# Drain of a two-layer cross-attention kernel: the last block's norm moved into the other block's attention, its maximum added by a matmul, and two statistics exchanging PSUM banks

## The edit

In the step of the last block (`tn is None`) the squares of `c0` are taken into the spare half of `x_raw`, summed by two fp32 matmuls into psA's bank 0, and the deviation and the normal of that block are made between the two halves of the other block's normalisation. In the drain the layer-1 score of block 7 takes its maximum from a second matmul with `select`, from `nmx` directly, in place of the two copies into `qs`. The first drain step has another order on TensorE, ScalarE and VectorE. In every step layer 0's variance goes to psF's bank 1 and layer 1's mean to bank 0, and the waits that guard the two banks move with them.

```diff
+        last_n0, last_sq = x_raw[:, 0], x_raw[:, 1]
+
+        def deviation_bank(l, tail):
+
+            return psA[:, 0, :] if tail and l == 0 else psF[:, 1, :]
+
+        def normalised(l, tail):
+            return last_n0 if tail and l == 0 else n[l][:]
...
-                if ty is not None:
+                if tx is not None and ty is not None:
                     spread_maximum(ty)
...
-                if l == 0 and ty is not None:
-                    wait(pe, dev_step[0], ty.count(2, 1))
-                elif l == 0:
+                if l == 0 and ty is None:
                     pe.wait_ge(kt_lo_ready, 2 * KC)
-                elif tx is not None:
+                elif l == 1 and tx is not None:
...
+            def scores_pair(l, t, p, tail=False):
 
                 if p == 0:
                     wait(pe, stacked[l], t.count(16 * N_STACK, 16 * N_STACK))
                     if t.half == 0:
                         wait(pe, ks_loaded[l], 16 * N_KEYS * t.batch() + 16 * N_KEYS)
-                    if l == 1:
+                    if l == 1 and not tail:
                         wait(pe, nmx_loaded, t.count(32, 32))
                 if p >= 2:
                     wait(pe, pr_ready[l], t.count(PAIRS, p - 1))
                 out = psS[:, p % 2, :]
-                last = pe.matmul(out, ks[l][:, p, :], qs[:, p // PPC, p % PPC, :], start=True, stop=l == 1 and t.half > 0)
+                if tail:
+                    pe.matmul(out, ks[l][0:Q_MAX, p, :], qs[0:Q_MAX, p // PPC, p % PPC, :], start=True, stop=False)
+                    if p == 0:
+                        wait(pe, nm_ready[1], t.count(1, 1))
+                    last = pe.matmul(out, select[0:H, p, :], nmx[0:H, :], start=False, stop=True)
+                else:
+                    last = pe.matmul(out, ks[l][:, p, :], qs[:, p // PPC, p % PPC, :], start=True, stop=l == 1 and t.half > 0)
                 if l == 0:
                     if p == 0:
                         wait(pe, nm_ready[0], t.count(1, 1))
                     last = pe.matmul(out, select[:, p, :], nm0[:], start=False, stop=True)
-                elif t.half == 0:
+                elif t.half == 0 and not tail:
                     last = pe.matmul(out[:, 0:KEYS], select[:, p, :], nm1[:, 0:KEYS], start=False, stop=True)
...
+                if l == 1 and tx is not None and tn is None:
+                    wait(pe, sq_ready[0], tx.count(1, 1))
+                    for m in range(KC):
+                        last = pe.matmul(deviation_bank(0, True), f(ones[:]), last_sq[:, m, :], start=m == 0, stop=m == KC - 1)
+                    last.then_inc(var_ready[0], 1)
+
                 if (l == 0 or tx is None) and tv is not None:
                     wait(pe, dev_step[1], tv.count(2, 1))
+                elif l == 0 and ty is not None:
+                    wait(pe, dev_step[0], ty.count(2, 1))
...
-                    w2(to, 0, 0, FG // 2, ty, tv)
-                    wait(pe, sqsum_ready[0], ty.count(1, 1))
-                    wait(pe, att_ready[1], tv.count(KC, KC))
-                    statistic(psF[:, 0, :], sqsum[:], var_ready[0])
-                    w2(to, 0, FG // 2, FG, ty, tv)
-                    wait(pe, zsum_ready, tv.count(1, 1))
-                    statistic(psF[:, 1, :], zsum[:], mean_ready)
-                    w2(to, 1, 0, FG - SUB, ty, tv)
+                    w2(to, 0, 0, FG, ty, tv)
+                    w2(to, 1, 0, 2, ty, tv)
                     for m in range(KC):
                         q1(ty, m, None)
-                    wait(pe, sqsum_ready[1], tv.count(1, 1))
-                    statistic(psF[:, 1, :], zsum[:], var_ready[1])
+                    wait(pe, att_ready[1], tv.count(KC, KC))
+                    wait(pe, zsum_ready, tv.count(1, 1))
+                    statistic(psF[:, 0, :], zsum[:], mean_ready)
                     for i in range(SUB):
+                        if i == SUB - 1:
+                            wait(pe, sqsum_ready[1], tv.count(1, 1))
+                            statistic(psF[:, 1, :], zsum[:], var_ready[1])
                         scores_max(1, ty, i)
-                        w2(to, 1, FG - SUB + i, FG - SUB + i + 1, ty, tv)
+                        w2(to, 1, 2 + i, 3 + i, ty, tv)
                     turn_max(1, ty, None, ty)
+                    w2(to, 1, 2 + SUB, FG, ty, tv)
                     attention(1, ty, None, None, ty, tv, to)
                     for g in range(FG):
                         w1(tv, g, None, ty)
-                        if g == FG - 3:
+                        if g == FG - 4:
                             wait(pe, zsum_ready, ty.count(1, 1))
-                            statistic(psF[:, 1, :], zsum[:], mean_ready)
+                            statistic(psF[:, 0, :], zsum[:], mean_ready)
...
+                        wait(pe, refined[1], tv.count(2 * KC, 2 * KC - 1))
+                    statistic(psF[:, 1, :], sqsum[:], var_ready[0])
                 if to is not None:
                     w2(to, 0, most, FG, ty, tv)
                 if tv is not None:
+                    wait(pe, att_ready[1], tv.count(KC, KC))
                     wait(pe, zsum_ready, tv.count(1, 1))
-                    statistic(psF[:, 1, :], zsum[:], mean_ready)
+                    statistic(psF[:, 0, :], zsum[:], mean_ready)
                 if tx.half == 0:
                     wait(pe, kb_ready[0], KB * tx.batch() + KC)
                 for i in range(SUB):
                     if i == SUB - 1 and tv is not None:
+                        wait(pe, dev_step[0], ty.count(2, 1))
                         wait(pe, sqsum_ready[1], tv.count(1, 1))
                         statistic(psF[:, 1, :], zsum[:], var_ready[1])
...
             def step(tn, tx, ty, tv, to):
                 first = tx is not None and ty is None
-                if ty is not None:
+                if tx is not None and ty is not None:
                     deviation(0, ty)
-                    if tx is None:
-                        normal_hi(0, ty)
+                elif ty is not None:
+                    normal_hi(0, ty, True)
+                    queries(1, ty)
                 if tv is not None:
                     if ty is not None:
 
                         wait(act, c1_ready, tv.count(KC, KC))
                         if to is not None:
                             wait(act, h_lo_ready, to.count(FG, FG))
-                        wait(act, sqsum_ready[0], ty.count(1, 1))
+                        if tx is not None:
+                            wait(act, sqsum_ready[0], ty.count(1, 1))
                         act.activation(sq[:], att[:], ACT.Square).then_inc(sq_ready[1], 1)
                     else:
                         act.preload_act_table_set("natural_log_exp_and_others")
-                    if tx is None and ty is not None:
-                        queries(1, ty)
                     if tx is not None:
                         normal_hi(0, ty)
                     deviation(1, tv)
@@ -1006,10 +1029,9 @@
                     if ty is not None:
                         for p in range(PAIRS):
                             exponential(1, ty, p, tx)
-                            if p == PPC - 1:
+                            if p == PPC + 1:
                                 normal_hi(1, tv)
-                            if p == PPC + 1:
-                                reciprocals(1, ty, 0, tx)
+                        reciprocals(1, ty, 0, tx)
                         reciprocals(1, ty, 1, tx)
...
+                    if p == PPC + 1 and tn is None:
+                        wait(act, c0_copied, tx.count(KC, KC))
+                        act.activation(last_sq, c0[:], ACT.Square).then_inc(sq_ready[0], 1)
                     if p == PPC + 1 and ty is not None:
                         reciprocals(1, ty, 0, tx)
-                wait(act, c0_copied, tx.count(KC, KC))
-                if tv is not None:
-                    wait(act, h_lo_ready, tv.count(FG, FG))
-                elif ty is not None:
-                    wait(act, sqsum_ready[0], ty.count(1, 1))
-                act.activation(sq[:], c0[:], ACT.Square).then_inc(sq_ready[0], 1)
+                if tn is None:
+                    deviation(0, tx, True)
+                else:
+                    wait(act, c0_copied, tx.count(KC, KC))
+                    if tv is not None:
+                        wait(act, h_lo_ready, tv.count(FG, FG))
+                    elif ty is not None:
+                        wait(act, sqsum_ready[0], ty.count(1, 1))
+                    act.activation(sq[:], c0[:], ACT.Square).then_inc(sq_ready[0], 1)
...
             def centre_1(t):
                 wait(dve, mean_ready, t.count(1, 1))
                 dve.wait_ge(zsum_ready, t.count(1, 1))
                 for m in range(KC):
-                    dve.scalar_tensor_tensor(att[:, m, :], att[:, m, :], cbe[:, m:m + 1], psF[:, 1, :], ALU.add, ALU.subtract).then_inc(c1_ready, 1)
```

(84 more changed lines are left out.)

## What the kernel has to compute

```python
# layer 0
score = einsum('bhqd,bhkd->bhqk', heads(x @ Wq.T + bq), heads(ctx @ Wk.T + bk)) * scale
attn = softmax(where(mask, -inf, score))
x = layernorm(x + (attn @ heads(ctx @ Wv.T + bv)) @ Wo.T + bo) * gamma + beta
# layer 1
scores = einsum('bhqd,bhkd->bhqk', Q_, K_) / D_HEAD ** 0.5     # causal
h = layernorm(softmax(scores) @ V_ + x) * ln_g + ln_b
out = gelu(h @ W1.T + b1) @ W2.T + b2 + h                      # D_FF = 1024
```

## Where the time went without the edit

| | before |
|---|---|
| median of 3 runs | 556.31 us |
| profiled execution, its own time | 556.26 us |
| span of its trace | 554.4 us |
| TensorE matmul busy | 499.2 us (90%) |
| VectorE / ScalarE / GpSimd busy | 331.0 / 303.0 / 202.1 us |
| TensorE's share of the chain that ended last | 78% |
| mean granted clock | 0.951 |

### Profiler output for the unedited kernel

How to read it: one execution, slowest core, us unless ns; L and a number is a source line. 1 busy time by engine, 2 the same in 40 slices (tenths; PEclk the granted TensorE clock), 3 DMA queues, 4 the chain that set the end, 5 groups by cost and what they waited for, 6 DMA issues and landing times.

```text
span 554.4 us, 7017 instructions
## 1 busy us (share of the span) xinstructions
PE 499.2 (90%) x2256; PEld 330.1 (60%) x2256; DVE 331.0 (60%) x460; ACT 303.0 (55%) x461; POOL 202.1 (36%) x160
## 2 busy tenths in 40 slices
PE   1997688695899999999999999999999998968997
PEld 1663644352466667766666667676667674515776
DVE  2533754648574877488748774786578655744310
ACT  1226215253588358735883587448844884336680
POOL 5130400034036333661273327611843154003652
PEclk9999688697899999999999999999999998978999
DMA  8770042506040525042504350334033310230011
GB/s 268 232 193 0 1 100 69 128 4 154 1 114 4 116 93 124 8 111 83 114 4 101 104 116 14 90 102 101 15 76 90 90 28 1 61 94 1 0 40 38
DMA packets 38385, 42.70 MB, mean 77 GB/s; under 512 B 17747, under 2 KB 21205, under 8 KB 38358
## 3 DMA queue, kind: packets, MB, share of 16 engines
q1 hardware_dynamic: 36100, 41.82, 29.4%
q10 hardware_dynamic: 2258, 0.54, 0.5%
HBM read 11.67 MB, written 5.24 MB: 31 GB/s over the span
## 4 chain that ended last, share of the span: by engine, by line
PE 78%; DVE 8%; ACT 4%; SPq 3%; DMA 3%; issue 3%; POOL 1%; ACTq 0%; DVEq 0%
PE psP L457 9%; PE psP L458 8%; PE psP L459 8%; PE psS L608 6%; PE psA L464 5%; PE psS L579 5%; PE psA L466 4%; PE psA L465 4%; PE psF L702 4%; PE psF L624 3%; PE psP L624 3%; PE psF L627 3%; PE psS L612 3%; PE psP L627 3%; PE psS L581 2%
## 5 line engine op out<-in xcount | busy, mean ns | idle before, releaser
L1395 POOL TENSOR_TENSOR h_lo<-h_f,h_hi 128x512 fp32r<-128x512 f32 x64 | 86.4, 1363 | 172.9 <-ACT h_hi L933 172.6
L1174 DVE TENSOR_REDUCE mx<-psS 128x8 f32<-128x512 f32 x128 | 82.5, 685 | 24.3 <-PE psS L581 12.6
L952 ACT ACTIVATE probs<-psS 128x512 f32<-128x512 f32 x128 | 69.8, 593 | 40.4 <-PE psS L612 14.5
L579 PE MATMUL psS<-kb_hi,q_hi 128*128 128x512 f32 x128 | 57.6, 484 | 5.5 <-DVE mx L1174 4.4
L608 PE MATMUL psS<-qs,ks 128*128 128x512 f32 x128 | 54.4, 445 | 7.7 <-DMA qs<-nmx 4.9
L457 PE MATMUL psP<-n_hi,w_hi 128*128 128x512 f32 x128 | 52.4, 409 | 0.6 <-DVE n_lo L1214 0.6
L927 ACT ACTIVATE h_f<-psP,b1f 128x512 f32<-128x512 f32 x64 | 43.9, 686 | 12.8 <-PE psP L459 9.0
L458 PE MATMUL psP<-n_lo,w_hi 128*128 128x512 f32 x128 | 50.3, 393 | 0.0
L459 PE MATMUL psP<-n_hi,w_lo 128*128 128x512 f32 x128 | 50.1, 392 | 0.0
L608 PEld LDWEIGHTS psS<-qs,ks 128*128 128x128 f32 x128 | 24.6, 194 | 33.4 <-issue 14.5
L457 PE MATMUL psP<-h_hi,w_hi 128*128 128x512 f32 x96 | 41.8, 436 | 0.0
(11 more groups left out here) (158 smaller groups left out, 1059.8 us busy)
## 6 DMA issues: line engine op xcount, KB each, us to landing
qs<-q_hi SPq DMA_DIRECT2D x128, 128.0 KB, 2.4
qs<-q_lo SPq DMA_DIRECT2D x64, 128.0 KB, 2.3
x_raw<-in_xT SPq DMA_DIRECT2D x8, 512.0 KB, 4.1
outT<-res SPq DMA_DIRECT2D x16, 256.0 KB, 2.1
raw_w<-in_w1T SPq DMA_DIRECT2D x1, 1024.0 KB, 9.8
raw_w<-in_w2T SPq DMA_DIRECT2D x1, 1024.0 KB, 11.2
ks<-kt_hi_scratch SPq DMA_DIRECT2D x32, 32.0 KB, 1.9
raw_wk<-in_wkT SPq DMA_DIRECT2D x2, 256.0 KB, 4.9
```

The source lines that it names most:

```text
L579: last = pe.matmul(psS[:, c, :], q_hi[l][:, c, tok], kb_hi[l][:, c, :], start=True, stop=not masked)
L952: act.activation(probs[:, p % NPB, :], psS[:, p % 2, :], ACT.Exp, scale=SCALE).then_inc(pr_ready[l], 1)
L1174: dve.tensor_reduce(mx[l][:, i, c * HC:(c + 1) * HC], psS[:, c, :].rearrange("p (h k) -> p h k", k=KEYS), AXX, ALU.max).then_inc(mx_ready[ ...
L1395: pool.tensor_tensor(h_lo[:, g, :], h_f[:, g % NHF, :], f(h_hi[:, g, :]), ALU.subtract).then_inc(h_lo_ready, 1)
```

## Forecast, written ahead of the run

TensorE was taken to bound the steady state, with the change acting mostly in the last full step and drain. Gains of 5.4 and 1.8 us sum to 7.2 at w1's start, giving 549.2 us, range 546.5 to 552.5.

## Measured

The edit saved 1.4% of the run time.

| | before | changed |
|---|---|---|
| median | 556.31 us (5 runs, 554.43 to 558.89) | 548.24 us (5 runs, 547.39 to 552.41) |
| ratio | | 0.9856, 95% interval 0.9814 to 0.9897 |
| profiled execution, span | 556.26, 554.4 us | 552.41, 550.6 us |

The change is faster by 8.07 us. The profiled execution of the changed kernel is the slowest of its five (the other four took 547.39 to 548.68 us), so its trace shows less than half of the gain; a second trace stands among the experiments.

What follows compares the result with a forecast made beforehand.

Steps and rivals of the forecast that it cites:

- The query product 4.5 us earlier: Drain: the query product no longer waits for block 7's normal, so rounded queries come at about 475.1, 4.5 us earlier.
- The squares nearly free: Last full step: two fp32 products for the squares run where TensorE waited anyway; the square before the last exponentials costs up to 1 us.
- The attention from 485.3, when the copies have landed: Drain: query copies end at about 485, the maximum needs no copy, so attention starts near 485.3, 5.4 us gained.
- The attention in about 11 us with the clock mostly held: Drain: pairs and values take about 10.1 us plus about 1 us wait for the reciprocal, against 12.9; 1.8 us gained.
- The exchanged banks worth about 0: Loop: swapped banks let one statistic start earlier and add waits that should be met; about 0.
- What follows only shifts: From w1 to the end: TensorE-bound (24.42 of 25 us busy), so this stretch only shifts.
- The other side: Swapped banks cost four loop steps and two peeled ones 1.2 us each, attention's clock stays colder: 7.2 lost, 5.4 won, about 558.

## Review

### Why the prediction held, and which of its steps did not

**The main cause.** The kernel went from 556.31 to 548.24 us because the attention of the last block starts some 6.6 us earlier in the drain (20.7 us behind its first w2 product against 27.3). That takes two things at once: the block's norm made in the step before, and no copy of its maximum behind the query copies. The early norm alone moves the start by 3.4 us, the maximum by matmul alone by 0.8, both together by 6.6. With the norm late again and all else as changed the kernel took 556.71 us (556.38 before on that chip). With the copy back and all else as changed it took 553.12 (555.86 before). With the matmul maximum alone it took 561.41 (555.86 before), slower, as its attention also took 17.1 us instead of 12.9. Each part alone leaves another wait: behind a late norm TensorE waits 3.7 us for the query copies in place of 4.43 for the maximum, and with an early norm it waits 3.02 us for the maximum. Together they leave no wait there. In the second trace of the changed kernel, an execution of 547.25 us, the drain is 6.0 us shorter (84.91 us from its first w2 product to the end, 90.92 before), and with the exchanged banks five steps of the loop take 1.6 us less.

**The query product 4.5 us earlier: right, and small.** The forecast put ten w2 groups of 0.69 us in front of it and the rounded queries at about 475.1. Its sum does not come out: ten groups and 2.9 us of products from 463.5 give 473.3, and 1.8 us have no term. The trace has the product 6.96 us behind the first w2 product (12.37 before) and the rounded queries at 472.32, 7.3 us earlier than before. Of the 2.8 us more, 1.7 us come from a drain that begins earlier (461.75 against 463.48), and the rest from that unnamed part: the rounding ends 10.6 us behind the first w2 product, where the forecast put it 11.6 behind and its named terms with a rounding of 0.69 us give 10.5.

**The squares nearly free: right.** TensorE had waited 1.72 us at that place for the last exponentials. The sum of the squares, 1.96 us long, fills it, and those exponentials start at 458.69 against 458.98. From block 7's mean to the first w2 product of the drain the kernels with the squares take 12.18 us in each of five traces. Of the five traces without them three take 12.05 us, but the one before the change takes 13.48 and that of the matmul maximum alone 13.67. In these two the last values of the step run at about half the clock (1.07 us for eight products at full clock):
```profile
460.19 1.66 PE L624 MATMUL psF<-probs,vb 128*32 128x512 f32 x8 [1.72 <-ACT probs L952]
461.54 2.01 PE L627 MATMUL psF<-probs,half 128*32 128x512 f32 x8
```
So the 1.3 us by which this stretch is shorter after the change come from the clock there. That the squares, by filling the wait, keep the clock up is not shown.

**The attention from 485.3, when the copies have landed: the wait was wrong, if by little.** It started at 482.45, and TensorE did not wait for the copies, which had by estimate landed at 481.9. The chain that ended last runs through the maximum instead, over its turn at 480.61 and the two w2 groups that TensorE does behind it, and on to the attention. The copies are only some 0.5 us ahead of that, so the forecast's gain at this place was near all the same.

**The attention in about 11 us with the clock mostly held: this step failed.** It took 16.6 us at a mean clock of 0.62 in one trace and 12.8 at 0.88 in the other, against 12.9 at 0.64 before. The cost that the forecast left out is that of eight more matmuls, which make the rows alternate between 96 and 16. They start 0.42 us apart at full clock and 0.72 at the low one. With both over all 128 rows they start 0.24 us apart (0.43 at the low clock), the attention takes 11.1 us with its wait of 1.4 us for the normalised values, the length that the forecast had named, and the kernel 546.26 us (555.86 before). So 1.7 us of the possible gain were lost to row shape, and in the slowest of the five executions 3.8 us more to the clock. That w2 groups ahead of the attention would hold the clock is borne out in one trace only: there it stood at 1.00 until 490.5, and by their mean clocks (0.956 to 0.959, against 0.944 in the first trace) four of the five first executions were like it. In the first trace TensorE had no idle record from 480.61 to 486.18 either, and the matmuls slowed from then on.

**The exchanged banks worth about 0: missed.** The banks exchanged alone gave 553.56 us against 556.00; 1.6 us of the 2.4 are seen in five steps of the loop (280.41 to 278.83 us). Some of the rest can be the clock in the last step, as above.

**What follows only shifts: nearly.** From w1 to the end the two traces of the changed kernel need 51.54 and 51.47 us against 50.75, with new waits of 0.4 us for the gelu. GpSimd now sums the residual between the low parts of w1's first and second groups; that this is what delays the gelu was not tried alone.

**The other side (slower banks and a cold attention, 558 us)** did not come as told, yet its second half is real: with the matmul maximum alone the attention ran at the low clock for 11 us (0.53) and the time was 561.41.

That the forecast of 549.2 us came so near the measured 548.24 is in part luck. It expected 7.2 us, all in the drain: 5.4 from an earlier start of the attention and 1.8 from a shorter one. The second trace has a span 9.0 us under the one before: 6.6 us from the earlier start and 0.1 from the attention's length, less 0.7 behind it, 1.6 (1.54 in this trace) in five steps of the loop, 1.3 in the last step and 0.15 ahead of the loop. The attention was not shorter as forecast, and the earlier drain start and the loop, which the forecast had put at nothing, made up for it.

### What to carry to other kernels

Where two producers feed one wait, removing the later one gains only up to the earlier one (0.8 us here), and a small cost that comes with it can turn that into a loss: the maximum by matmul alone took 561.41 us with 96 and 16 rows and 554.59 with 128 (555.86 and 556.00 before). A small-row matmul is not cheap because it is small: next to matmuls of another row count its weight load was not hidden here, and the same two matmuls with zeroed rows up to 128 cost less. Compare traces from a landmark inside the stretch that changed, as spans also hold the chance of the start-up.

### What the runs showed of the hardware

- Weight loads of 0.18 to 0.19 us are hidden behind the matmul before when both use 128 rows (starts 0.24 us apart) and exposed when rows alternate between 96 and 16 (0.42). The Trainium skill, "TensorE: Matmul & The Clock Gate", section "The mechanism" of Part 3, says in one line that a weight load overlaps a matmul in flight only when their row groups (the strips of 32 rows that an instruction uses) differ; it also names a load into a background weight buffer as a second way. Here the loads that use the same 128 rows are the ones that overlap, which goes against that line and would fit the second way, and those of 16 rows after 96 do not; the measurement decides. No other row counts were tried.
- The clock fell while TensorE ran without a gap. In the changed kernel's first trace TensorE was busy 3.75 of the 3.75 us from 482.45 to 486.20, at a clock of 1.00, and then the row-limited matmuls slowed from 0.42 to 0.72 us apart (starts at 486.73 and 487.46). With 128 rows in the one trace taken the clock stayed at 1.00 from 483.7 to 494.8, although TensorE was busy only 3.40 of the first 3.80 us there and 8.53 of 11.1 in all. TensorE was thus busier where the clock fell than where it held. That the row shape makes it fall is not shown: in the second trace of the changed kernel the same instructions ran at 1.00 until 490.5. Its two levels here are full speed, 2.4 GHz, and half of it, 1.2 GHz. The Trainium skill, "TensorE: Matmul & The Clock Gate", section "What's actually happening", names the same two, and the long stretches at 1.00 and the stretch below at about half agree.

The changed kernel's first trace, two stretches within its attention:
```profile
486.00:492.00 6.00, 6.00 (x21) 1.60 (x20) 1.87 (x2) 2.58 (x4) 0.00 (x0) 0.53 0.00 0
492.00:500.00 8.00, 7.22 (x22) 2.40 (x23) 2.83 (x4) 3.03 (x6) 0.00 (x0) 0.50 0.00 0
```
What decides between the two courses of the clock from one execution to the next was not found.
